# Attention blocks with a residual network and two layer norms: where ScalarE takes its logarithm, and how VectorE spaces its small steps

**Trace summary.** How to read it: one execution, slowest core, us unless ns; L and a number is a source line. 1 busy time by engine, 2 the same in 40 slices (tenths; PEclk the granted TensorE clock), 3 DMA queues, 4 the chain that set the end, 5 groups by cost and what they waited for, 6 DMA issues and landing times.

```text
span 185.9 us, 4532 instructions
## 1 busy us (share of the span) xinstructions
PE 167.2 (90%) x1009; PEld 125.7 (68%) x1009; DVE 159.4 (86%) x976; ACT 159.2 (86%) x588; POOL 140.7 (76%) x238
## 2 busy tenths in 40 slices
PE   2959899999999999999999999999999999999400
PEld 1335667887777777778777778777777777787200
DVE  1484579999999999999999999999999999877780
ACT  2255699999999999999999999999999999988621
POOL 4233566589888888888888888898888888974633
PEclk9987999999999999999999999999999999999955
DMA  3899867778878657666666666777735111222113
GB/s 101 198 218 210 216 184 203 199 187 228 228 217 228 185 161 204 195 180 179 175 188 185 173 192 190 196 197 202 199 114 150 39 45 55 89 80 63 56 56 113
DMA packets 70075, 30.12 MB, mean 162 GB/s; under 512 B 20000, under 2 KB 70048, under 8 KB 70048
## 3 DMA queue, kind: packets, MB, share of 16 engines
q1 hardware_dynamic: 68480, 29.31, 58.3%
q10 hardware_dynamic: 1568, 0.53, 1.3%
HBM read 21.43 MB, written 8.39 MB: 160 GB/s over the span
## 4 chain that ended last, share of the span: by engine, by line
PE 71%; POOL 11%; issue 6%; ACT 4%; DVE 3%; DMA 2%; SPq 1%; POOLq 0%; DVEq 0%; ACTq 0%
PE y_ps L615 14%; PE sx_ps L603 13%; PE y_ps L610 13%; PE z_ps L631 12%; PE z_ps L625 12%; POOL o L243 5%; POOL u L235 3%; PE pt_ps L593 3%; PE z_ps L620 3%; DMA adj<-in_adj 2%; ACT sq_junk L517 1%; POOL prob L216 1%; ACT y L503 1%; ACT pT L490 1%; POOL score L229 1%
## 5 line engine op out<-in xcount | busy, mean ns | idle before, releaser
L243 POOL TENSOR_SCALAR o<-r,rstd,nmr 128x128 f32<-128x128 f32 x96 | 41.8, 449 | 8.6 <-DVE nmr L348 8.6
L603 PEld LDWEIGHTS sx_ps<-pT,x 128*128 128x128 f32 x256 | 33.7, 193 | 15.9 <-issue 13.4
L235 POOL TENSOR_TENSOR u<-x,b_bc 128x512 f32<-128x512 f32 x32 | 40.8, 1273 | 0.0
L356 DVE SCALAR_TENSOR_TENSOR z_ps<-z_ps,rstd,g_bc 128x128 f32<-128x128 f32 x128 | 36.2, 351 | 0.2
L517 ACT ACTIVATE sq_junk<-z_ps 128x128 f32<-128x128 f32 x128 | 33.7, 277 | 2.9 <-PE z_ps L631 1.7
L615 PE MATMUL y_ps<-y,W_sb 128*128 128x512 f32 x64 | 35.9, 643 | 0.2
L631 PEld LDWEIGHTS z_ps<-W3c,y 128*128 128x128 f32 x256 | 32.5, 191 | 4.7 <-ACT y L509 1.6
L289 DVE CUSTOM_DVE_ANT_0 e_junk<-xe,own_ps 128x128 f32<-128x128 f32 x128 | 34.5, 277 | 1.0 <-PE own_ps L581 0.9
L631 PE MATMUL z_ps<-W3c,y 128*128 128x128 f32 x256 | 33.9, 275 | 1.5 <-ACT y L509 1.5
L603 PE MATMUL sx_ps<-pT,x 128*128 128x128 f32 x256 | 34.2, 277 | 0.5 <-ACT pT L490 0.5
L223 POOL TENSOR_TENSOR score<-adj,e_lk 128x256 f32<-128x256 f32 x32 | 19.6, 612 | 19.0 <-ACT e_lk L483 14.4
(11 more groups left out here) (64 smaller groups left out, 228.5 us busy)
## 6 DMA issues: line engine op xcount, KB each, us to landing
x<-in_x SPq DMA_DIRECT2D x32, 256.0 KB, 3.1
out<-o SPq DMA_DIRECT2D x32, 256.0 KB, 3.2
xe<-in_x SPq DMA_DIRECT2D x63, 128.0 KB, 3.4
adj<-in_adj SPq DMA_DIRECT2D x64, 64.0 KB, 2.8
W_sb<-in_L_gnn_W ACTq DMA_DIRECT2D x3, 64.0 KB, 3.5
xe<-in_x ACTq DMA_DIRECT2D x1, 128.0 KB, 2.8
W_sb<-in_L_gnn_W SPq DMA_DIRECT2D x1, 64.0 KB, 2.0
b_bc<-in_L_gnn_b ACTq DMA_DIRECT2D x1, 64.0 KB, 4.3
```

Source lines behind the costliest of these rows:

```text
L235: pool.tensor_tensor(u[g % 4][:, :, :], xt[g % RING][:, :, :], each_tile(b_bc), ALU.add).then_inc(u_made, 1)
L243: last = pool.tensor_scalar(o[g % RING][:, s, :], r[g % RING][:, s, :], rstd[(g + 1) % RING][:, 1, s:s + 1], nmr[g % RING][:, s:s + 1], op ...
L356: last = V.scalar_tensor_tensor(z_ps[g % 3][:, s, :], z_ps[g % 3][:, s, :], rstd[g % RING][:, 0, s:s + 1], g_bc[:, :], op0=ALU.mult, op1=A ...
L603: last = T.matmul(sx_ps[:, s * P:(s + 1) * P], xt[g % RING][:, s, :], pT[g % 2][:, s, :, :].rearrange("p t i -> p (t i)"), start=True, sto ...
```

**Starting point.**

| what | value |
|---|---|
| time, median of 3 runs | 187.12 us (186.84 to 188.02) |
| the profiled execution's own time | 187.73 us |
| its span in the profile | 185.9 us |
| busy, whole span: PE, DVE, ACT, POOL | 167.2, 159.4, 159.2, 140.7 us |
| busy in 120 to 140 us (20 us): PE, DVE, ACT, POOL | 20.00, 19.28, 19.49, 17.55 us |
| granted clock of PE in 120 to 140 us | 1.00 |
| chain of waits, largest shares | PE 71%, POOL 11%, issue 6%, ACT 4% |
| from the `attend` at 128.47 us to the next at 133.40 us | 4.93 us |

**Computes.**

```python
Wh = h @ W                                     # Whc: blocks of 64 rows
e = leaky(Whc @ a, 0.2)
scores = softmax(blocks * e[..., :, None], axis=-1)
out = einsum('bcij,bcjf->bcif', scores, Whc)
y = leaky(out @ W1 + b1, 0.01)
y = leaky(y @ W2 + b2, 0.01)
z = (y @ W3 + b3) + out
z = (z - mean(z)) / sqrt(var(z) + 1e-5) * ln_g + ln_b
x = layernorm(x + z)                           # the same form, with no gain or bias
```

**Change tried.** ScalarE takes `logs(n - 1)` ahead of `prob_copy(n + 1)`, and `root(n - 1)` stays behind the copies. VectorE takes `inverses` ahead of the first logit sum, has two logit sums ahead of `newton_1` and one between each two Newton steps, none between `newton_3` and `scaled_z`, and does both halves of `mean_variance` in a row ahead of `mean_times_rstd`. No instruction is added or removed.

```diff
                 moments_copy(n - 1)
+                inverses(n + 2)
                 e_sums(n + 4, 0)
-                inverses(n + 2)
+                e_sums(n + 4, 1)
                 newton_1(n - 1)
-                e_sums(n + 4, 1)
+                e_sums(n + 4, 2)
                 newton_2(n - 1)
-                e_sums(n + 4, 2)
+                e_sums(n + 4, 3)
                 newton_3(n - 1)
-                e_sums(n + 4, 3)
...
                 mean_variance(n - 1, 0)
+                mean_variance(n - 1, 1)
                 mean_times_rstd(n - 2)
-                mean_variance(n - 1, 1)
...
                 hidden_1(n)
+                logs(n - 1)
                 prob_copy(n + 1)
-                logs(n - 1)
                 root(n - 1)
```

**Estimate beforehand.** A ring through PE and ACT was taken to bound the loop; a push 0.08 us over the slack in 31 groups, 2.5 us, gave 189.6 us. Range 187.1 to 193.0 us, its upper end set by the wait for the aggregates.

**Outcome.** New time over old: 1.0047, so close to no change.

The changed kernel took 188.13 us (median of 15 runs) against 187.12 us before: a ratio of 1.0047, with a 95% interval of 1.0026 to 1.0068. It is slower by about 0.9 us by that ratio. A ratio here is taken over the executions in the chip's faster state only, so it can differ a little from that of the two medians. The profiled execution took 187.94 us, with a span of 186.1 us.

A forecast was written before the change was run, and what follows sets the result against it.

The forecast's parts named there:

- What bounds the loop: Steady loop, 4.93 us a group: attend, third product, ACT's squares, hidden_1, then a copy or layer PE takes next.
- The push of 0.2 us: Before the attend: the logarithm, now ahead of the copies of probabilities, pushes them back by about 0.2 us.
- The slack of 0.12 us: Before the attend's weight load: the copies had about 0.12 us to spare; 0.08 us over it, in 31 groups, 2.5 us.
- The wait for the aggregates, at most 3 us: At the moved logarithm, which needs both aggregates: little wait, at most 0.1 us a group, 3 us in all.
- VectorE's idle time at the first Newton step gone, with no gain: At newton_1: DVE's idle 0.18 us goes, but DVE isn't what bounds PE.
- The weight load hides the push: At the attend: products follow the load by 0.27 us, over the 0.2 us push; time stays 187.1 us; within 1%, chance 0.32.

**Why the prediction had the direction right and the size wrong.**

The main cause of the measured 0.5% is ScalarE's logarithm, put between hidden_1 and the copies of probabilities. It brings the copies, and with them the attend's first weight load, 0.19 us late. The copies had about 0.16 us to spare, so each of some 28 groups pays 0.03 us: the loop went from 4.935 to 4.963 us a group, 0.77 us in all. VectorE's part, taken alone, changed nothing that the runs show: a ratio of 1.000 and the same 4.935 us a group.

Rows of the kernel before that the points below use: the first Newton step, the squares and the second layer.

```profile
128.69 0.17 DVE L328 SCALAR_TENSOR_TENSOR own_ps<-own_ps,y 128x8 f32<-128x8 f32 x1 [0.18 <-ACT y L533]
...
130.67 0.28 ACT L517 ACTIVATE sq_junk<-z_ps 128x128 f32<-128x128 f32 x1
...
132.44 0.30 PEld L615 LDWEIGHTS y_ps<-y,W_sb 128*128 128x128 f32 x2
132.44 1.12 PE L615 MATMUL y_ps<-y,W_sb 128*128 128x512 f32 x2
```

- **What bounds the loop: right.** The prediction named a ring from the attend through the third product, ScalarE's squares and hidden_1 back to PE, into a copy or a layer. In the kernel before it closes through the second layer: the layer's weight load started 0.05 us after hidden_1 ended (132.39, then 132.44 us), and the attend came 0.96 us later. A spare logarithm ahead of hidden_1 cost 0.188 us a group, its full length.
- **The push of 0.2 us: right in size, by a rounding.** The prediction took the logarithm's 0.30 us less an overlap of 0.14 us, which is 0.16 us, and called it about 0.2 us. Measured 0.19 us, as the copies started 0.76 us after hidden_1 instead of 0.57 us. With 0.16 us and its own slack the sum would have been 31 x 0.04 = 1.2 us, nearer to the measured loss, but by two errors that cancel.
- **The slack of 0.12 us: this is the term that failed.** The prediction took 0.15 us as the least time between a weight load and its products, read at the third product. There the products stood behind another product that was still running, so 0.15 us was no lower bound. With the attend truly held up by its weights, in the changed kernel, the products are recorded 0.08 us after the load and last 1.08 us instead of 1.05 us, which makes 0.11 us. With a second logarithm ahead of the copies it is 0.03 us and 1.13 us, again 0.11 us, so the figure doesn't hang on the loss that it explains. The slack was 0.27 - 0.11 = 0.16 us. The overrun is 0.19 - 0.16 = 0.03 us and not 0.08 us, and the loss 28 x 0.03 = 0.8 us and not 2.5 us. A difference of two nearly equal terms was multiplied by 31, so an error of 0.04 us in the slack and of 0.01 us in the push made the answer three times too large.
- **The wait for the aggregates, at most 3 us: it is nothing in the changed kernel, and large without VectorE's part.** With the two aggregates in a row, and one logit sum fewer between the first Newton step and the scaling of z, they end 0.12 us before the logarithm starts, and the logarithm follows hidden_1 by the 0.57 us that the copies did before, so it isn't held up. The two changes brought the aggregates 0.31 us forward against the squares (from 1.77 to 1.46 us after their start), not the 0.1 us that was forecast. With ScalarE's part alone the kernel took 191.6 us (ratio 1.0231) and 5.077 us a group: there the logarithm waits for the aggregates, and logarithm, root, Newton steps, statistics and aggregates form a ring of their own of 5.07 us: 1.23 us from the logarithm to the first Newton step, 3.75 us from there to the end of the aggregates (128.69 to 132.44 us in the kernel before), and 0.09 us to the next logarithm. With the same order but a logarithm of ones, that waits for no aggregate, the loop took 4.967 us. By the same sum VectorE's new order, 3.62 us in place of 3.75 us in the changed kernel, makes a ring of 4.94 us, just under the loop of 4.963 us, so it makes the wait vanish with 0.02 to 0.03 us to spare. So of the 0.14 us that ScalarE's part alone costs, 0.11 us are this wait and 0.03 us the push. The prediction saw that VectorE's new order eases the wait, but not that the two parts belong together.
- **VectorE's idle time at the first Newton step gone, with no gain: right.** In the kernel before, that step waited 0.18 us for the root in each group. VectorE's part alone gave a ratio of 1.000 (0.9977 to 1.0024), and the same 4.935 us a group. In the changed kernel the waits of that step for the root fell from 33 to 7; ScalarE now waits for the second layer instead, 5.4 us in all. ScalarE's idle time is no sign of a gain either: with one more logarithm in the changed kernel it was busy for 19.32 us of 20 us, less than the 19.49 us before, in a loop of 5.153 us.
- **The weight load hides the push: this was named as the way to no loss.** It is most of the truth. 0.16 of 0.19 us are hidden. The Trainium skill ("TensorE: Matmul & The Clock Gate", section "Step-by-step: what each phase is for") says that PE can pull a weight load ahead of products in flight; the trace agrees, with the attend's load at 133.13 us before the change while the second layer's products are recorded until 132.44 + 1.12 = 133.56 us. A load that starts 0.27 us ahead of its products can come late by 0.16 us unnoticed, and by no more: the next 0.19 us, a second logarithm, cost 0.190 us.

Still open: the exact size of the loss in the medians. The interval of 1.0026 to 1.0068 holds the 0.77 us of the loop. But the first attend of the even part lies anywhere from 29.25 to 30.71 us over eight profiled kernels, and 17 executions of the kernel before lie between 187.07 and 188.28 us, so the times alone can't tell 0.77 us from 1.0 us. No run here tells what moves the start. The kernels with a spare logarithm were run once each; what they show is their loop, which repeats to about 0.01 us from group to group.

**What to carry to other kernels.**

When two engines are nearly full, find the rings that cross both and add each one up from a timeline; a move of work within one engine's order costs nothing until a ring through it is longer than the one that sets the pace, and then it costs all of the excess, in each round. Slack ahead of a product is the time from its weight load to its products less the least such time, and that least time has to be read where the product was truly held up by its weights, not where it stood behind another product. Two moves in one change can be worth nothing and a loss by themselves and still belong together: here VectorE's part alone gave 0, ScalarE's part alone +2.3%, and both +0.5%.

**What the runs showed of the hardware.**

A late weight load is partly hidden in the record. In the changed kernel the recorded start of the attend's products stayed where it was relative to the second layer (0.96 us behind it, before and after), and the delay showed as a longer record of the eight products, 1.08 us for 1.05 us. All of it is in the first of them, 0.30 us for 0.27 us. With one more logarithm the start moved as well, to 1.11 us behind the layer, and the first product took 0.35 us and the eight 1.13 us. In all three kernels PE shows no idle time there.

An added 128x8 logarithm of 0.32 us cost ScalarE 0.19 us (it started at 131.24 us, and the copies behind it at 131.43 us), since the next instruction starts before its record ends.
